# Order of two ScalarE copies in each step of a fused cross-attention and feed-forward kernel

### Which function is being tuned?

```python
# x: 16 sequences x 128 tokens x 256; ctx the same; g_xattn, g_ffn: one number each
x = x + tanh(g_xattn) * cross_attention(layernorm(x), ctx)      # 16 heads of 16
x = x + tanh(g_ffn) * ffn(layernorm(x))

def bit_linear(x, w):            # int8 tokens, ternary weights
    s = 127 / clip(max(abs(x), -1), 1e-5);  t = 1 / clip(mean(abs(w)), 1e-5)
    return (clip(round(x * s), -128, 127) / s) @ (clip(round(w * t), -1, 1) / t).T

def ffn(x):
    h = bit_linear(x, w1)                     # 256 -> 1024
    h = depthwise_conv(h, 3 taps along tokens, per channel) + bias
    return bit_linear(silu(h), w2)            # 1024 -> 256
```

### What was edited?

In `step` of ScalarE's program, `raw_copy` of the step's even tile stands ahead of `norm2_copy` and no longer behind it. Steps with tiles that run through `step` are 6 to 14; the last step, 15, has a program of its own, which is left alone.

```diff
                 if seq(n):
                     q_copy(n)
+                for T in tiles[0:1]:
+                    raw_copy(T)
                 if seq(d):
                     norm2_copy(d)
-                for T in tiles[0:1]:
-                    raw_copy(T)
                 for T in last[1:2]:
                     outer_product(T)
                 exponent(b, 0)
```

### What did one profiled run look like?

How to read it: one execution, slowest core, us unless ns; L and a number is a source line. 1 busy time by engine, 2 the same in 40 slices (tenths; PEclk the granted TensorE clock), 3 DMA queues, 4 the chain that set the end, 5 groups by cost and what they waited for, 6 DMA issues and landing times.

```text
span 213.7 us, 6119 instructions
## 1 busy us (share of the span) xinstructions
PE 197.2 (92%) x2258; PEld 161.2 (75%) x2258; DVE 180.5 (84%) x384; ACT 158.1 (74%) x272; POOL 145.8 (68%) x215
## 2 busy tenths in 40 slices
PE   6899899999999998999999999999989849898895
PEld 6788779778788877887887888777757736776784
DVE  4366769998999997998988989888899989998982
ACT  2347576675867879998998999898989855975541
POOL 2620320853427569878989888897878898999871
PEclk9999999999999999999999999999999997999999
DMA  5999411113022120202302010000002224486743
GB/s 148 306 342 285 152 29 53 39 51 87 17 74 47 45 87 15 74 17 74 66 25 64 14 28 14 5 15 0 3 0 49 52 49 104 94 101 172 127 127 121
DMA packets 29120, 16.95 MB, mean 79 GB/s; under 512 B 17546, under 2 KB 28834, under 8 KB 29090
## 3 DMA queue, kind: packets, MB, share of 16 engines
q1 hardware_dynamic: 29090, 16.55, 30.1%
HBM read 10.50 MB, written 2.11 MB: 59 GB/s over the span
## 4 chain that ended last, share of the span: by engine, by line
POOL 41%; issue 21%; PE 20%; DVE 11%; DMA 3%; ACT 2%; POOLq 0%; SPq 0%; DVEq 0%; ACTq 0%
POOL y L484 11%; POOL hid L465 4%; POOL w2f L472 4%; POOL xT L428 4%; POOL xT L430 3%; POOL xn L449 3%; POOL rstd L437 3%; PE ps_score L650 2%; POOL var L434 2%; POOL xq L457 2%; PE ps_av L673 2%; DVE smax L1238 2%; PE ps_proj L616 2%; PE ps_max L660 2%; PE ps_proj L880 2%
## 5 line engine op out<-in xcount | busy, mean ns | idle before, releaser
L1238 DVE TENSOR_REDUCE smax<-ps_max 128x8 f32<-128x1024 f32 x31 | 37.9, 1222 | 11.1 <-PE ps_max L660 8.4
L995 ACT ACTIVATE prob<-ps_score 128x1024 f32<-128x1024 f32 x32 | 32.6, 1020 | 9.7 <-PE ps_score L650 9.1
L484 POOL TENSOR_TENSOR y<-y,tap 128x508 f32<-128x508 f32 x30 | 39.0, 1303 | 0.9 <-DVE y L1295 0.6
L650 PE MATMUL ps_score<-Qs,KT 32*128 32x128 f32 x512 | 37.1, 282 | 0.8 <-DVE smax L1238 0.3
L650 PEld LDWEIGHTS ps_score<-Qs,KT 32*128 32x128 f32 x512 | 31.2, 186 | 8.2 <-issue 4.1
L660 PE MATMUL ps_max<-KT,QT 32*128 32x256 f32 x248 | 35.1, 400 | 0.0
L1295 DVE SCALAR_TENSOR_TENSOR y<-hid,conv,y 128x508 f32<-128x508 f32 x24 | 24.1, 1009 | 0.8 <-ACT y L1033 0.8
L449 POOL TENSOR_SCALAR xn<-xn,qa 128x256 f32<-128x256 f32 x16 | 8.5, 533 | 22.6 <-DVE qa L1278 22.5
L660 PEld LDWEIGHTS ps_max<-KT,QT 32*128 32x128 f32 x248 | 21.1, 184 | 0.1
L472 POOL TENSOR_SCALAR w2f<-y,zmax 128x1024 f16<-128x1024 f32 x16 | 17.9, 1119 | 2.6 <-DVE zmax L1426 1.4
L1421 DVE TENSOR_REDUCE zmax<-y 128x1 f32<-128x1024 f32 x16 | 19.3, 1208 | 0.1
(11 more groups left out here) (143 smaller groups left out, 488.7 us busy)
## 6 DMA issues: line engine op xcount, KB each, us to landing
cin<-ctxT SPq DMA_DIRECT2D x16, 128.0 KB, 3.3
xres<-x SPq DMA_DIRECT2D x16, 128.0 KB, 4.8
out<-xres SPq DMA_DIRECT2D x16, 128.0 KB, 1.7
xT<-xT SPq DMA_DIRECT2D x12, 128.0 KB, 2.2
norm_bc<-norm_dram SPq DMA_DIRECT2D x12, 128.0 KB, 3.3
w1f<-w1T SPq DMA_DIRECT2D x1, 1024.0 KB, 7.7
w2f<-w2T SPq DMA_DIRECT2D x1, 1024.0 KB, 7.1
wk<-wkT SPq DMA_DIRECT2D x1, 256.0 KB, 2.7
```

Source lines behind the costliest of these rows:

```text
L484: gp.tensor_tensor(y3[:, :, 0:P - 1], y3[:, :, 0:P - 1], tap_buffer(T), ALU.add).then_inc(conv_gp, 1)
L650: mm = pe.matmul(ps_score[:, i * 512 + j * P:i * 512 + (j + 1) * P], KT[b % 3][rows, j * P:(j + 1) * P], Qs[rows, j * P:(j + 1) * P], star ...
L995: act.activation(prob[pair][:, :], ps_score[:, :], ACT.Exp, scale=DH ** -0.5).then_inc(exp_done, 1)
L1238: dve.tensor_reduce(dst, first_max(n, pair)[:, :].rearrange("p (g t e k) -> p g t e k", g=PG, t=KD, e=2), AX.X, ALU.max).then_inc(max_done, 1)
```

### How fast was the old version?

| | before |
|---|---|
| time, median of 3 | 216.11 us (216.01 to 216.25) |
| profiled execution, its own time | 215.48 us |
| its span in the profile | 213.7 us |
| TensorE matmul busy | 197.2 us, 92% |
| VectorE busy | 180.5 us, 84% |
| ScalarE busy | 158.1 us, 74% |
| GpSimd busy | 145.8 us, 68% |
| mean granted TensorE clock | 0.992 |
| 78.5 to 146.5 us: TensorE, VectorE, ScalarE, GpSimd busy | 66.90, 59.89, 61.62, 58.24 of 68.00 us |

### What happened to the run time?

New time over old: 0.9959, so close to no change.

| | before | after |
|---|---|---|
| time, median of 6 | 216.06 us | 215.21 us |
| ratio of the times, 95% interval | | 0.9959 (0.9949 to 0.9969) |
| profiled execution, its own time | 215.48 us | 215.20 us |
| its span | 213.7 us | 213.3 us |
| TensorE, VectorE, ScalarE, GpSimd busy, 75 to 150 us | 73.90, 66.66, 67.22, 62.67 us | 73.98, 67.20, 67.21, 63.63 us |

The change makes the kernel 0.85 us faster, 0.4%, and the interval excludes no change. The times of the kernel after lie between 214.86 and 215.41 us. No operation was removed; work moved closer together. The two profiled executions lie closer than the medians, 0.28 us: the one of before ran 0.6 us under its median.

A forecast was written before the change was run, and what follows sets the result against it. The prediction took TensorE to set the pace, busy 66.90 of 68.00 us, with ScalarE's exponential still delaying row_stage(s, 1). Its terms, -0.5 + 0.5 us, summed to no change: 216.1 us, within 215.4 to 216.8.

The forecast's parts named there:

- step 7 gains 0.47 us: In step 7 norm and raw wait for GpSimd's shift until 79.73; raw leaves the chain and gives back its 0.47 us.
- three or four later steps lose 0.15 us each: Of steps 8 to 14, three or four lose 0.15 us through a later exponential, some 0.5 us in all.
- Two places of TensorE's stream hang on ScalarE: ScalarE can delay the odd tile's product, waiting for raw, and row_stage(s, 1), waiting for the exponential; before, both hang on one copy.
- The exponential comes later: On ScalarE, the exponential still stands behind raw, norm and tap; its chain ends near 127.9, 0.15 us later than before.
- Such a step therefore loses 0.15 us: TensorE gains at the odd product but waits for the exponential at row_stage(s, 1), so the step loses about 0.15 us.
- the other gaining steps were put at nothing to 0.07: Among steps 8 to 14, those not losing 0.15 us are level or gain 0.07 us.
- The terms of the sum: Step 7's gain and the later steps' loss, -0.5 + 0.5 us, giving no change.
- The rival in the prediction: Exponential keeps up, 0.1 to 0.2 us idle before odd product won in nine steps: 215.0 us; faster by over 0.2%: chance 0.25.
- The norm's own reader: VectorE's maximum starts over a microsecond after the norm's copy and does not feel the copy coming later.

### Why was the prediction wrong?

The prediction was no change, 216.1 us within 215.4 to 216.8: step 7 gains 0.47 us, and three or four later steps lose 0.15 us each, because the exponential, the second thing that TensorE waits for, comes later. Measured were 215.21 us, a ratio of 0.9959, 0.2 us below that range.

The main cause: in each step TensorE makes two products of the first feed-forward layer, an even and an odd one. The odd one waits until ScalarE has copied the even one to raw, and this copy had stood in ScalarE's program behind the copy of the norm (`norm2_copy`), which waits for GpSimd's shift. TensorE had been idle there for 0.93, 0.35, 0.29 and 0.27 us in the steps 7, 9, 11 and 13; after the change it does not wait for raw in any step. With raw ahead of the norm's copy, the second half of the scores (`row_stage(s, 1)`, below: the scores), counted from the even product, comes 0.61 us earlier in step 7, and 0.22, 0.15 and 0.12 us earlier in the steps 9, 11 and 13. With the swap in step 7 alone the kernel gained 0.3% (ratio 0.9969), with the swap in all other steps 0.2% (0.9978).

Point by point:

- Two places of TensorE's stream hang on ScalarE, the odd product at raw and the scores at the exponential: right.
- The exponential comes later in the steps in which the even product, not the shift, is last: right, and in size for two of the steps. From the even product's weight load to the exponential's end it was 127.76 - 124.57 = 3.19 us in step 12 before and is 127.22 - 123.87 = 3.35 us after, about the 0.15 us foretold, and step 14 is the same. Step 8 was misread: there GpSimd's shift had been early, the norm's copy started 0.59 us ahead of raw and held nothing back, and the exponential came 0.40 us later (2.95 us, then 3.35 us).
- Such a step therefore loses 0.15 us: this is the step that failed. The 0.18 us between the exponential's end and the scores was charged as the hand-over between the engines, so any delay of the exponential was passed on in full. It was slack. The hand-over is 0.05 us: in the kernel after, the scores start 0.04 to 0.06 us behind the exponential in each of the steps 7 to 14. The remaining 0.13 us were TensorE's own way there, from the odd product over the transposes and the key projection, and they swallowed the delay. In step 8 the slack was 0.37 us, and it swallowed the 0.40 us but for 0.03. Steps 8, 12 and 14 lost 0.03 to 0.04 us.
- The same slack was missing from every gain, since TensorE, held at raw, had come to the scores that much after the exponential. Step 7 was put at 0.47 and gave 0.61; the other gaining steps were put at nothing to 0.07, and the steps 9, 11 and 13 gave 0.22, 0.15 and 0.12. The exponential itself, counted from the even product, came only 0.50, 0.08, 0.02 and -0.01 us earlier in these four; the rest of each gain is the slack. The terms of the sum were -0.5 us (step 7) and +0.5 us (the others); measured were -0.61 and -0.44.
- The rival in the prediction, TensorE reaches the scores earlier and the exponential keeps up, is what happened, but it was priced in each of nine steps at 215.0 us. The gain came in four of them, more than half of it in step 7 (and 0.05 us in step 10). That 215.0 us lies close to the measured 215.21 is therefore in part luck.
- Not foreseen: 0.28 us given back ahead of step 10, where TensorE waited for a transposing DMA that landed 4.3 us after its issue in place of 2.3 (last section).
- The norm's own reader did not feel the later copy: right. VectorE's maximum in step 12 starts at 126.86, behind its own reduction over the scores, and the copy ended at 125.69.

Rows of the kernel before had carried the answer. The distance from the first weight load of the key projection to that of the scores was 1.09 or 1.10 us in each step from 6 to 13 of the kernel before, whether the exponential had ended 0.42 us or 0.17 us ahead. Step 8 is the case:

```profile
90.08 1.02 ACT L995 ACTIVATE prob<-ps_score 128x1024 f32<-128x1024 f32 x1
90.43 0.97 PEld L592 LDWEIGHTS ps_proj<-cin,wk 128*128 128x128 f32 x8
...
91.52 0.19 PEld L650 LDWEIGHTS ps_score<-Qs,KT 32*128 32x128 f32 x2
```

against step 9:

```profile
99.57 1.01 ACT L995 ACTIVATE prob<-ps_score 128x1024 f32<-128x1024 f32 x1
99.66 0.97 PEld L592 LDWEIGHTS ps_proj<-cin,wk 128*128 128x128 f32 x8
...
100.76 0.19 PEld L650 LDWEIGHTS ps_score<-Qs,KT 32*128 32x128 f32 x2
```

A start that keeps its distance to the work ahead of it on its own engine, while its distance to the other engine's event varies, is held by its own engine. Step 14 seems to say the contrary. Of the steps 6 to 14 before the change it is the only one where the profile itself names the exponential as what released the scores:

```profile
146.09 0.19 PEld L650 LDWEIGHTS ps_score<-Qs,KT 32*128 32x128 f32 x2 [0.21 <-ACT prob L995]
```

The scores start 0.16 us behind the exponential's end (145.93), which reads like the price of a hand-over. After the change the same row comes 0.05 us behind it, so 0.16 us cannot be that price:

```profile
145.33 0.19 PEld L650 LDWEIGHTS ps_score<-Qs,KT 32*128 32x128 f32 x2 [0.26 <-ACT prob L995]
```

After the change TensorE's own way takes 3.37 us from the even product to the scores, and the kernel needs 3.40. With the tap (`outer_product` of the odd tile, which stands ahead of the exponential on ScalarE) moved behind the exponential as well, it came down to 3.37 and stayed there, while the exponential ended 0.41 us early; the time was another 0.4 us lower by the ratios (0.9940 against 0.9959, with intervals that touch), half of it in step 7. So in that kernel this part of a step is bound by TensorE's own work.

What stays open is the end of the program. The lead of 0.76 us at `row_stage(14, 1)` is near the 0.85 us of the medians, but in the two profiled executions half of it is lost again: a transpose on TensorE whose weights load at 172.66 before loads them at 172.30 after. It waits for a chain of GpSimd's operations. These rows stand in that chain before the change:

```profile
162.29 0.90 POOL L449 TENSOR_SCALAR xn<-xn,qa 128x256 f32<-128x256 f32 x1 [0.21 <-DVE qa L1278]
163.28 0.61 POOL L452 TENSOR_SCALAR qa<-qa,w_mean 128x1 f32<-128x1 f32 x1
...
168.23 0.26 POOL L439 TENSOR_SCALAR shift<-mv,rstd 128x1 f32<-128x1 f32 x1
...
169.13 0.73 POOL L477 TENSOR_SCALAR zdeq<-zmax,w_deq 128x1 f32<-128x1 f32 x1
```

and these after:

```profile
161.55 1.48 POOL L449 TENSOR_SCALAR xn<-xn,qa 128x256 f32<-128x256 f32 x1 [0.21 <-DVE qa L1278]
163.12 0.31 POOL L452 TENSOR_SCALAR qa<-qa,w_mean 128x1 f32<-128x1 f32 x1
...
167.78 0.78 POOL L439 TENSOR_SCALAR shift<-mv,rstd 128x1 f32<-128x1 f32 x1
...
169.19 0.31 POOL L477 TENSOR_SCALAR zdeq<-zmax,w_deq 128x1 f32<-128x1 f32 x1
```

The first pair loses 0.28 us. Shift is 0.52 us longer, but zdeq, two operations behind it, is 0.42 us shorter, so this pair loses only 0.1 us. From 162.29 to the transpose it is 10.37 us before and 10.75 us after. The same stretch took 10.36 or 10.37 us with the new order in all steps but step 7, with the tap behind the exponential as well, and with the odd product moved on TensorE; it took 10.74 us with the new order in step 7 alone. So it is not the new order as such that costs the 0.4 us: with the tap moved too, the new order had the short stretch. One profile of each kernel does not tell whether a kernel always has the same one of the two lengths; the execution of before that was profiled was 0.6 us faster than its median.

### What carries over to other kernels?

Before charging a gap between one engine's end and another's start as a hand-over, look at the same pair of operations in several steps, and at the distance to the work ahead on the waiting engine: the constant one of the two binds. Where two waits of one engine hang on the same chain, put first what the binding engine waits for, and let the copy with a slack reader wait for a late input: in an in-order queue a late input holds back everything behind it. Then test the second wait by itself, as it takes over once the first is gone.

### What did the runs show of the hardware?

From the end of ScalarE's exponential to the weight load on TensorE that waited for it, it took 0.04 to 0.06 us in the steps 7 to 14 of the kernel after.

GpSimd's shift, a `TENSOR_SCALAR` on 128x1 numbers, runs 16 times in a kernel, and its time goes with what VectorE does beside it. Where VectorE's `SCALAR_TENSOR_TENSOR` on 128x508 ran beside it for 0.6 us or more, it took 0.73 to 0.79 us (7 times before, 9 times after); the others took 0.26 or 0.27 us, but for two in each kernel with 0.45 and 0.56 us. The rows of the open end fit: shift at 167.78 after ran beside it and took 0.78 us, shift at 168.23 before had ended when it began at 168.75, and zdeq at 169.13 before ran beside it and took 0.73 us. No run was made to try this by itself.

A transposing DMA from SBUF to SBUF, one 128x256 bfloat16 tile, landed 2.3 us after its issue in some steps and up to 4.3 us in others, with the same 1.17 us in the issuing row. The transposing DMA of sequence 7 is the last that the even product of step 10 needs. In the kernel after it was issued at 101.48, its landing was 4.3 us, and TensorE loaded the weights at 105.89. The view of that transposing DMA, first in the kernel after (operation, count, durations in ns, then the time to its landing), then with the new order in step 7 alone:

```profile
L304 SPq DMA_TRANSPOSE xqT<-xq x1: 1174/1174/1174, 101.5 to 101.5; - x1
DMA to landing us min/median/max: 4.3/4.3/4.3
```

```profile
L304 SPq DMA_TRANSPOSE xqT<-xq x1: 1175/1175/1175, 101.4 to 101.4; - x1
DMA to landing us min/median/max: 2.3/2.3/2.3
```

The three kernels with a landing of 4.3 us there (the one after, the one with the tap behind the exponential, and the one with TensorE's odd product behind the key projection) are the three that took 5.89 to 5.91 us to the even product of step 10 in place of 5.63. The Trainium skill, Perfetto Trace Analysis, section "DMA Instruction — HWDGE (DVE, Sync)", says that the profiler's window of such an instruction ends with the issuing engine's part, and that the movement of the data lies outside it. The trace agrees: the issue rows are 1174 and 1175 ns long, the landings 2 us apart. In the same three kernels the issuing row of the context load that follows, 2.3 us behind, is 1.14 to 1.24 us long, against 0.33 or 0.34 us in the other three. Why the transpose landed later in some kernels was not tried.
